# Two row maxima negated by tensor_scalar instead of tensor_reduce, and a wait moved ahead of the top-k's first maximum

## The edit

The negated maxima of the two tiles of a pair were made by a `tensor_reduce` over one element each, with `negate`. They are now made by a `tensor_scalar` that multiplies the two values by -1. The wait on `th`, which the last maxima of a pair raise, stood before the first `match_replace` of the next pair (for every pair but the very first). It now stands before that pair's first `max`.

```diff
                     if n == 0:
                         cht.need(done[1])
-                        v.tensor_reduce(nmx0[:, y, :], vals0[:, y, :, 0:1], AX, ALU.max, negate=True)\
-                         .then_inc(s["mx"], 1)
+                        v.tensor_scalar(nmx0[:, y, :], vals0[:, y, :, 0], -1.0, None, ALU.mult).then_inc(s["mx"], 1)
 
                 def replace(p, n):
                     y = p % 2
                     src = ssb0[:, y, :] if n == 0 else work0[:, :]
-                    if n == 0 and b * 64 + p:
-                        v.wait_ge(s["th"], (b * 64 + p) * 2)
                     for i, (lo, hi) in enumerate(TK.parts(p)):
...
                             if gp >= 2:
                                 v.wait_ge(s["k"], gp * 2 - 2)
                                 v.wait_ge(s["e"], gp * 2 - 2)
+                            if gp:
+                                v.wait_ge(s["th"], gp * 2)
                         if r % 2 == 0:
                             maxima(p - 1, r // 2)
```

## The computation

```python
scores = jnp.einsum('bhqd,bhkd->bhqk', q, k) / math.sqrt(D_HEAD)
scores = jnp.where(causal, neg_inf, scores)
vals, idx = jax.lax.top_k(scores, K_S)            # K_S = 32
masked = jnp.full_like(scores, -jnp.inf)
masked = jnp.put_along_axis(masked, idx, vals, axis=-1, inplace=False)
attn = jax.nn.softmax(masked, axis=-1)
out = jnp.einsum('bhqk,bhkd->bhqd', attn, v)
```

## The kernel as it stood

| what | before |
|---|---|
| median of 3 runs | 5791.26 us (5786.64 to 5792.41) |
| the profiled execution | 5791.26 us, span 5789.3 us |
| PE busy | 4469.0 us (77%) |
| DVE busy | 4009.6 us (69%) |
| ACT busy | 2738.6 us (47%) |
| POOL busy | 1903.5 us (33%) |
| DVE `nmx<-vals` reduction, L1543 | 256 times, 155 ns each |
| DVE first-round MAX8, L1536 `vals<-ssb` | 512 times, 746 ns each |
| POOL `keep<-ssb,vals`, L1926 | 512 times, 1721 ns each |
| POOL `pr<-keep,pr`, L1931 | 512 times, 1285 ns each |

### One profiled run, no edit

How to read it: one execution, slowest core, us unless ns; L and a number is a source line. 1 busy time by engine, 2 the same in 40 slices (tenths; PEclk the granted TensorE clock), 3 DMA queues, 4 the chain that set the end, 5 groups by cost and what they waited for, 6 DMA issues and landing times. The chain is left out here.

```text
span 5789.3 us, 83299 instructions
## 1 busy us (share of the span) xinstructions
PE 4469.0 (77%) x30341; PEld 2878.0 (50%) x30341; DVE 4009.6 (69%) x8423; ACT 2738.6 (47%) x6039; POOL 1903.5 (33%) x1563
## 2 busy tenths in 40 slices
PE   4554578998677779999777678999777677999766
PEld 2333345666434455666533454666533453666334
DVE  6999957888786746888787646888787645223630
ACT  2444425766254533667345442666445351554333
POOL 2666612444322421444323430444243430000001
PEclk7566689999788889999888799999888798999888
DMA  3000001000311120000211130000131111000312
GB/s 127 12 12 26 1 22 25 19 13 15 59 18 66 43 98 22 16 19 15 53 18 57 51 105 22 13 13 13 29 52 36 64 42 44 11 11 13 61 67 70
DMA packets 113332, 213.58 MB, mean 37 GB/s; under 512 B 25728, under 2 KB 70632, under 8 KB 109552
## 3 DMA queue, kind: packets, MB, share of 16 engines
q1 hardware_dynamic: 104736, 190.94, 12.1%
q0 software_dynamic: 6144, 16.79, 0.9%
q10 hardware_dynamic: 2048, 0.53, 0.0%
HBM read 154.38 MB, written 49.73 MB: 35 GB/s over the span
## 5 line engine op out<-in xcount | busy, mean ns | idle before, releaser
L1536 DVE MAX8 vals<-work 128x8 f32<-128x128 f32 (+7 forms) x1536 | 1082.7, 746 | 0.2
L1926 POOL TENSOR_SCALAR keep<-ssb,vals 128x128 bf16<-128x128 f32 (+7 forms) x512 | 875.1, 1721 | 0.0
L1553 DVE MATCH_REPLACE8 work<-vals,work 128x128 f32<-128x128 f32 (+7 forms) x1024 | 752.2, 742 | 0.0
L480 PE MATMUL ring<-ident,pr 128*128 128x128 f32 x2031 | 431.7, 334 | 400.0 <-POOL pr L1931 363.3
L1913 POOL TENSOR_TENSOR pool_step<-ones 128x2 f32<-128x2 f32 x256 | 49.6, 194 | 2045.1 <-DVE vals L1536 2042.6
L585 PE MATMUL pA<-SC 128*128 128x512 f32 (+3 forms) x1536 | 616.0, 510 | 70.5 <-ACT SC L1219 34.1
L1931 POOL TENSOR_TENSOR pr<-keep,pr 128x128 f32<-128x128 bf16 (+7 forms) x512 | 647.6, 1285 | 0.0
L1536 DVE MAX8 vals<-ssb 128x8 f32<-128x128 f32 (+7 forms) x512 | 361.0, 746 | 297.0 <-ACT ssb L1146 296.7
L480 PEld LDWEIGHTS ring<-ident,pr 128*128 128x128 f32 x2031 | 296.8, 171 | 532.9 <-POOL pr L1931 388.7
L1685 DVE TENSOR_REDUCE nmax<-pA 128x1 f32<-128x512 f32 (+7 forms) x512 | 384.3, 751 | 251.9 <-PE pA L586 251.5
L1158 ACT ACTIVATE prT<-ring 128x512 f32<-128x512 f32 (+1 forms) x675 | 336.2, 500 | 359.0 <-PE ring L480 357.9
(11 more groups left out here) (262 smaller groups left out, 8568.3 us busy)
## 6 DMA issues: line engine op xcount, KB each, us to landing
SC<-in_w SPq DMA_DIRECT2D x64, 512.0 KB, 7.1
stage<-parts SPq DMA_DIRECT2D x384, 64.0 KB, 2.4
parts<-SC SPq DMA_DIRECT2D x72, 256.0 KB, 2.8
SC<-parts SPq DMA_DIRECT2D x144, 128.0 KB, 7.7
SC<-in_wqkv SPq DMA_DIRECT2D x32, 384.0 KB, 2.9
rows_out<-SC SPq DMA_DIRECT2D x92, 128.0 KB, 1.7
SC<-rows_in SPq DMA_DIRECT2D x20, 512.0 KB, 3.9
SC<-in_ffn_we SPq DMA_DIRECT2D x4, 2048.0 KB, 10.2
```

The lines of the kernel that those rows point to most:

```text
L480: mm = pe.transpose(r[:, blk % 4 * P:blk % 4 * P + P], pr0[:, p % 2, blk * P:blk * P + P], ident[:, :])
L1536: m = v.max(vals0[:, y, i, 8 * n:8 * n + 8], src[:, lo:hi])
L1553: done[i] = cht.mark(v.match_replace(out=work0[:, lo:hi], in_to_replace=vals0[:, y, i, 8 * n:8 * n + 8], in_values=src[:, lo:hi], imm_valu ...
L1926: pool.tensor_scalar(keep0[:, lo:hi], ssb0[:, p % 2, lo:hi], vals0[:, p % 2, i, TOPK - 1:TOPK], None, ALU.is_ge).then_inc(s["k"], 1)
```

## Timing with the edit

The edit cost 0.86% of the run time.

The kernel with the change took 5840.65 us (5838.97 to 5842.33) beside 5791.84 us before: 49 us slower, a ratio of 1.0086 with a 95% interval from 1.0068 to 1.0103. The profiled execution has a span of 5838.9 us. Every engine does the same instructions as before; only DVE's busy time moved much, from 4009.6 to 4088.3 us.

What follows compares the result with a forecast made beforehand. DVE was taken to bound the first top-k, and later to be not the only limit. The terms 77 + 105 + 5 = 187 us, cut to 180 us, gave 5970 us, with a range of 5815 to 6100 us.

Steps and rivals of the forecast that it cites:

- the two large terms of the sum: POOL holds of the tensor_scalar: 77 us for 64 first top-k pairs, 105 us for the other 192 pairs.
- The main cause: In each pair, DVE's tensor_scalar waits on a POOL instruction, as the reduction did not; called the main term.
- The operation swap saves nothing by itself: At the negated maxima: the tiny reduction takes 0.15 us, a tiny tensor_scalar 0.17 us, so no saving.
- A tiny strided operand does not escape the hold: A strided 128x4 tensor_scalar took 0.37 us, ending with POOL's instruction; if a two-element one escapes, the time is 5780 us.
- The hold per pair in the first top-k: First top-k: the tensor_scalar waits under POOL's selection, 1.2 us a pair, 64 pairs, 77 us, all on the path.
- the 3.51 us memset: POOL memset beside which four 128x256 DVE tensor_scalars took 4.69 us, cited as evidence of the wait on POOL.
- The wait: Between adjoining pairs, the next first MAX waits for the last MAX before: 0.1 us at most, under 10 us in all.
- The later batches: Other 192 pairs, between attention work: holds of 1.1 us each, 210 us of DVE, half reaching the end, 105 us.
- In the first top-k nearly everything counts: First top-k, 80 to 720 us: nothing beside it, bound by DVE, 621.87 of 640 us busy.

## Review

### Why the prediction was wrong in its size and right in its cause

Forecast were 5970 us, 180 us slower, in a range of 5815 to 6100 us; measured were 5840.65 us, 49 us slower. The way was right; the size was more than three and a half times too large. The range held the time by its wide lower end alone, which is luck more than reckoning: neither of the two large terms of the sum came near what was measured. And a change of under 2% counts as the same, the outcome to which I had given 0.12; 0.84 lay on slower.

**The main cause.** DVE's two-element tensor_scalar is held while POOL works, and the tensor_reduce it replaced is not. With this operation alone exchanged, the kernel was 32.6 us slower (ratio 1.0056, 1.0039 to 1.0073): two thirds of the 49 us. The moved wait alone cost 9 us (1.0013, 1.0004 to 1.0023). The remaining 7 us are within what the intervals leave open; the runs of the kernel before that stand beside these two also have a median 2.5 us lower than those beside the full change.

**The operation swap saves nothing by itself: right.** With POOL idle the tensor_scalar takes 0.169 us and the reduction 0.155 us, and the next instruction follows either after 0.08 us, counted from start to start.

**A tiny strided operand does not escape the hold: right.** It rested on one 128x4 tensor_scalar of the trace before, stretched from 0.17 to 0.37 us beside a POOL instruction, and that was thin: just ahead of it, another one beside the same kind of POOL instruction was not stretched.

```profile
3425.06 0.95 POOL L2004 DMA_INDIRECT SC<-rows_out,slot_u  x1 [0.30 <-issue]
3425.09 0.17 DVE L1427 TENSOR_SCALAR ve<-mv 128x4 f32<-128x4 f32 x1
```

Of the 256 new ones, the median took 0.37 us and the longest 1.76 us. The Trainium skill, "VectorE: DVE Perf Modes", section "What auto-detection actually checks", has a mode that uses both ports open to a single-source operation with source and destination in SBUF whose outermost non-unit dimensions are both even or equal. By its holds the trace agrees, for a shape of 128x2 and an input stride of 32 elements.

**The hold per pair in the first top-k: the mis-sized term.** I took a held tensor_scalar to wait for the end of POOL's instruction, as behind the 3.51 us memset, and came to 1.2 us a pair and 77 us. In fact DVE was let in at about 0.4 of POOL's selection, the comparison of the scores with the 32nd value. By width of that selection, from the traces (POOL's time as the profile gives it, and the median time from its start to the end of a held tensor_scalar):

| POOL tensor_scalar, columns | its time, us | held DVE instruction done after, us |
|---|---|---|
| 512 | 1.56 | 0.70 |
| 640 | 1.88 | 0.81 |
| 768 | 2.20 | 0.92 |
| 896 | 2.52 | 1.02 |
| 1024 | 2.84 | 1.13 |

In the first top-k the delay of DVE's next instruction came mostly to 0.21, 0.42, 0.63 and 0 us for pairs with selections of 1024, 896, 768 and 640 columns, on average 0.27 us a pair and 18 us in all: a quarter of my 77 us. That the point of release is what counts was shown by letting POOL do the wide part of each pair first: the tensor_scalar then comes 1.33 us into the wide selection, its median in that stage fell from 0.506 to 0.170 us, and the stage, from its first maximum to its last, took 661.7 instead of 673.8 us (646.4 before). The same turn on the old kernel changed nothing (0.9999).

**The wait: more than I gave it where it counts.** I put "0.1 us at most where pairs adjoin, under 10 us in all". Where one pair follows the other without a pause, its first maximum used to start 0.08 us ahead of the end of the last one of the pair before; now it starts 0.13 us behind it. That is 0.21 us, at 57 such places of the first top-k, 12 us there. Alone it came to 9 us over the whole kernel (2 to 13 us by the interval), so the bound held, though not by its reasoning: the price was twice mine, and in its trace only the first top-k paid it.

**The later batches: the price too high, and the share too.** This was the larger miss, 105 us forecast where the time grew by 20. I counted 1.1 us for each of 192 pairs, 210 us, and half of it as reaching the end. In the trace DVE is busy only 54 us more after the first top-k, and the time there grew by 20 us. DVE's idle time shrank by 34 us. Where DVE is ready before the scores or the products, a hold only shortens a wait; a line of DVE's waits before and the same after (us in total, times, longest):

```profile
DVE vals L1536 <- ACT ssb L1146: 296.7, 96, 14.5
```

```profile
DVE vals L1536 <- ACT ssb L1146: 274.0, 91, 14.4
```

With the wait alone moved, the time behind the first top-k did not grow at all, and with the operation alone exchanged it grew by 14 us, of 31 us over that whole trace. Which of the later holds pass through was not taken apart by a run of its own.

**In the first top-k nearly everything counts.** I had all of DVE's loss there on the path, as DVE is busy nearly throughout (634.50 of 670 us with the stretch just behind it). From its first maximum to its last the stage took 27.4 us more. Against that stand 18 us of holds, 12 us of lost overlap between pairs and 2 us of longer match_replaces, 32 us, while DVE's waits for the scores shrank by 4 us. This part of the reasoning stands.

### What to carry to other kernels

A DVE instruction of two elements is not priced by its size when GpSimd is at work: look at when in the program it comes, and take an operation that the trace shows running beside GpSimd untouched. Size a hold by instructions of the same kind that met, and read whether the next instruction was delayed or lengthened too; a memset's hold did not give the length of a selection's. And a wait on an engine's own last result costs the overlap of two instructions even when nothing else is late, here 0.21 us, so it is better placed where the engine pauses anyway.

### What the runs showed of the hardware that was not expected

**A POOL selection holds DVE's tensor_scalar in two ways, with a free stretch between.** In the traces, a tensor_scalar that comes 0.49 to 0.83 us into a 1024-column selection holds DVE until it is done, at 1.13 us. One that comes from 1.15 to 1.76 us takes its 0.17 us. One that comes from 1.97 us on ends with POOL's instruction, but does not delay the start of the next one. Right at POOL's start there was no hold either: seven that came 0.03 to 0.05 us into a 640-column selection took 0.17 us, while those that came from 0.06 us on were held. In the full change, a selection of 1024 columns from 274.32 to 277.16:

```profile
274.32 2.84 POOL L1925 TENSOR_SCALAR keep<-ssb,vals 128x1024 bf16<-128x1024 f32 x1
...
276.43 0.76 DVE L1543 TENSOR_SCALAR nmx<-vals 128x2 f32<-128x2 f32 x1
276.50 0.08 DVE L1550 MATCH_VALUE_LOAD work<-vals,ssb 128x8 f32 x1
276.57 0.93 DVE L1550 MATCH_REPLACE8 work<-vals,ssb 128x256 f32<-128x256 f32 x1
```

The tensor_scalar lasts until 277.19, just past POOL's end, while the load behind it starts after 0.07 us. But the match_replace takes 0.93 us instead of 0.40: what is spared at the start is paid there. Why a selection holds in this way no run here shows. The Trainium skill, "SBUF — State Buffer", section "Who interferes with whom", has the shared pair held "for the whole instruction". The measurement differs, at least by the profile's times: with 896 columns the held instruction was done 1.02 us into 2.52, and the next one had started by then.

**POOL's multiplication holds to its end.** In POOL's tensor_tensor `pr<-keep,pr` no free stretch was seen: every tensor_scalar that came 0.22 to 0.82 us into one of 1024 columns (2.14 us) was done 2.16 us after its start, and those that came 0.14 to 1.39 us into one of 768 columns (1.65 us) were done after 1.68 us. One meeting in the second batch's attention:

```profile
1647.84 2.53 POOL L1930 TENSOR_TENSOR pr<-keep,pr 128x128 f32<-128x128 bf16 x2
1648.63 1.76 DVE L1543 TENSOR_SCALAR nmx<-vals 128x2 f32<-128x2 f32 x1
1650.31 0.08 DVE L1550 MATCH_VALUE_LOAD work<-vals,ssb 128x8 f32 x1
```

Here the next instruction comes 1.68 us later, more than the 1.1 to 1.2 us that I had put on every pair. About 30 of the 256 met a multiplication.

**DVE's max, match_replace and tensor_reduce are not held.** With the wait alone moved, 256 reductions took 0.154 to 0.159 us, 189 of them while a selection of POOL ran, and no max or match_replace took over 0.02 us more than the median of its width. The longer match_replaces came only behind the new tensor_scalar, nearly always directly.
